# Attention phases of a decoder: earlier front of the next group, value projections moved into the next body, norm scaling moved to ScalarE, and one router moved within a dense MoE body

## The diff under test

In the attention phases the scaling of the norm, four VectorE instructions for a group (x minus mean, times rstd), becomes four ScalarE activations with a scale and a bias; VectorE makes the bias, minus mean times rstd, in one small instruction. The projection of keys moves one unit earlier (except in L2X) and behind the values, the projection of queries one unit earlier, and so does the spreading of keys; the reading of the projected keys on VectorE moves from the end of unit `units-lead+2` behind the sums of that unit. Both halves of the value projection, and their copies on ScalarE, leave the last unit of the body and come in the first unit of the next group's body. In L1F the router of the next group follows the transposes directly, and its VectorE steps start one tile earlier. In both dense MoE phases the activation and the product of hidden tile 1 leave the end of the body, where VectorE had waited for the last down projection, for the start of the next one.

```diff
@@ -69,8 +69,8 @@
     first = 0 if ph == L1F else 1
-    route = [2, 2, 2, 3, 3, 3, 3, 3, 3] if ph == L1F else list(range(3, 12))
-    return dict(stats=0, scale=first, turn=first + 1, router=first + 2, route=route, ranks=8,
+    route = [1, 1, 1, 2, 2, 2, 3, 3, 3] if ph == L1F else list(range(3, 12))
+    return dict(stats=0, scale=first, turn=first + 1, router=1 if ph == L1F else first + 2, route=route, ranks=8,
                 weights=4 if ph == L1F else 12)
@@ -105,7 +105,7 @@
         "x_updated": every_phase, "var_ready": every, "rstd_ready": every,
-        "xn_ready": every, "xnt_psum": every, "xnt_ready": every,
+        "xn_ready": every, "norm_shift": {ph: 1 for ph in ATT}, "xnt_psum": every, "xnt_ready": every,
         "ctx_landed": {L0X: 16, L1X: 16, L2X: 16, L3X: 16}, "ctx_values_landed": {L1X: 32, L2X: 16},
@@ -251,6 +251,7 @@
         rstd = sb("rstd", [P, 4])
+        shift = sb("shift", [P, TILES])
         res_shift = sb("res_shift", [P, TILES])
@@ -790,14 +791,15 @@
-            def spread_keys(a, front):
+            def spread_keys(a, front, heads=None):
...
                 m = 4 if a.dh == 8 else 10
-                if a.ph != L1X:
+                heads = range(a.hq) if heads is None else heads
+                if a.ph != L1X and heads[0] == 0:
                     eng.wait_ge(*at("kt_ready"))
                 sources = [a.ctxt[:, 0:NT]] if a.ph == L1X else [a.ctxt[:, 0:NT], kt] if a.ph == L2X else [kt]
-                for h in range(a.hq):
+                for h in heads:
                     for k, src in enumerate(sources):
@@ -807,7 +809,8 @@
                                                  ACT.Copy, scale=headmask[:, m + h:m + h + 1])
-                ins.then_inc(S["kbd_ready"].sem, 1)
+                if heads[-1] == a.hq - 1:
+                    ins.then_inc(S["kbd_ready"].sem, 1)
@@ -882,22 +885,40 @@
                 for u in range(units):
-                    if front and u == units - a.lead + 3:
+                    if ph == L2X and front and u == units - 2:
                         eng.wait_ge(*at("scores_psum", 2 * units))
-                        spread_keys(a, front)
+                        spread_keys(a, front, (0, 1))
                     eng.wait_ge(*at("scores_read", 2 * u + 2))
                     eng.activation(a.sc[u % 4], a.sc[u % 4], ACT.Exp).then_inc(S["exp_ready"].sem, 1)
+                    if front and u == units - a.lead + 1:
+                        eng.wait_ge(*front.at("norm_shift"))
+                        for t in range(TILES):
+                            ins = eng.activation(xn[:, t, :], xs[:, bass.ds(front.tile(t), 1), :]
+                                                 .rearrange("p a f -> p (a f)"), ACT.Identity,
+                                                 bias=shift[:, t:t + 1], scale=rstd[:, t:t + 1])
+                        ins.then_inc(S["xn_ready"].sem, 1)
                     if u >= 1:
...
                         turned(units - 1, late, None)
-                    if front and u == units - 1 and ph != L1X:
-                        v_hold(a, front, 0)
+                    if u == 0 and late and ph != L1X:
+                        v_hold(a, Front(ph, i, 0), 0)
+                        v_hold(a, Front(ph, i, 0), 1)
+                    if front and u == units - 2:
+                        if ph != L2X:
+                            eng.wait_ge(*at("scores_psum", 2 * units))
+                        spread_keys(a, front, (2, 3) if ph == L2X else None)
                     if u == 0 and ph == L0X:
...
                         eng.wait_ge(*at("xn_kept"))
+                    if front and u == units - a.lead and turns:
+                        ctxt_out(a, front.at, 0)
+                    if front and u == units - a.lead + 1:
+                        if turns == 2:
+                            ctxt_out(a, front.at, 1)
+                        xnt_out(ph, front.at)
                     if u == 1:
@@ -907,16 +928,7 @@
                         eng.wait_ge(*at("xn_moved_on"))
-                    if front and u == units - a.lead and turns:
-                        ctxt_out(a, front.at, 0)
-                    if front and u == units - a.lead + 1:
-                        if turns == 2:
-                            ctxt_out(a, front.at, 1)
-                        xnt_out(ph, front.at)
-                if front:
-                    if ph != L1X:
-                        v_hold(a, front, 1)
-                else:
+                if not front:
                     turned(units - 1, at, late)
@@ -962,11 +974,9 @@
                     hand_over()
-                    silu(1, front.at)
                     return
                 for f in range(1, tiles):
-                    if f >= 2:
-                        silu(f, at)
+                    silu(f, at)
                     if front:
@@ -1344,11 +1352,9 @@
                         turn_context(a, front.at, 0)
-                    if front and u == units - a.lead + 2 and ph != L1X:
-                        if ph == L0X:
-                            eng.wait_ge(*at("v_held", 2))
+                    if front and u == units - 3 and ph == L2X:
                         project_keys(a, front.at)
-                    if front and u == units - a.lead + 3 and ph != L1X:
+                    if front and u == units - 2 and ph != L1X:
                         project_queries(a, front.at)
@@ -1357,23 +1363,28 @@
                         turn(units - 1, late, None)
+                    if front and u == units - a.lead + 1:
+                        if turns == 2:
+                            turn_context(a, front.at, 1)
+                        if ph in (L0A, L3A):
+                            eng.wait_ge(*at("v_held", 2))
+                        turn_tokens(ph, front.at, turns)
+                    if u == 0 and late and ph != L1X:
+                        project_values(a, at, 0)
                     if front and u == units - 1:
...
                         values(units - 2 + u, late, None)
+                    if u == 0 and late and ph != L1X:
+                        project_values(a, at, 1)
+                    if front and u == units - 3 and ph in (L0A, L0X, L3A):
+                        if ph == L0X:
+                            eng.wait_ge(*at("v_held", 2))
+                        project_keys(a, front.at)
                     if u == 1 and late:
                         project_out(late)
-                    if front and u == units - a.lead + 1:
-                        if turns == 2:
-                            turn_context(a, front.at, 1)
-                        if ph in (L0A, L3A):
-                            eng.wait_ge(*at("v_held", 2))
-                        turn_tokens(ph, front.at, turns)
-                    if front and u == units - 1 and ph != L1X:
-                        project_values(a, front.at, 0)
-                        project_values(a, front.at, 1)
                 if front:
@@ -1910,6 +1921,8 @@
                     norm(front).then_inc(S["xn_ready"].sem, 1)
+                    STT(shift[:, :], mv[:, :, 0], -1.0, rstd[:, :], ALU.mult, ALU.mult)\
+                        .then_inc(S["norm_shift"].sem, 1)
                     mask_in(ph, front.at)
@@ -1966,13 +1979,17 @@
                         sums(units - 1, late, None)
+                    if front and u == units - 2 and ph != L2X:
+                        keys_in(ph, front.at)
                     if u == 2 and late:
...
                     if front and u == units - a.lead + 1:
-                        norm_scale(front).then_inc(S["xn_ready"].sem, 1)
-                    if front and u == units - a.lead + 2:
+                        eng.wait_ge(*front.at("rstd_ready"))
+                        STT(shift[:, :], mv[:, :, 0], -1.0, rstd[:, :], ALU.mult, ALU.mult)\
+                            .then_inc(S["norm_shift"].sem, 1)
+                    if front and u == units - 3 and ph == L2X:
                         keys_in(ph, front.at)
@@ -2097,12 +2114,11 @@
                     hidden(0, front.at)
-                    hidden(1, front.at)
                     return
...
                 for f in range(tiles):
-                    if f >= 2:
+                    if f >= 1:
                         hidden(f, at)
@@ -2114,8 +2130,6 @@
                     hidden(0, front.at)
-                    eng.wait_ge(*at("down_done", tiles))
-                    hidden(1, front.at)
                 add_out(i, at)

```

## The computation

```python
def _layernorm(x, axis=-1, eps=1e-05):
    m = jnp.mean(x, axis=axis, keepdims=True)
    v = jnp.var(x, axis=axis, keepdims=True)
    return (x - m) / jnp.sqrt(v + eps)
...
def _L0_attn_ref(x, Wq, bq, Wk, bk, Wv, bv, Wo, bo):          # 16 heads of 8, one key head
    q = apply_rope((x @ Wq + bq).reshape(B, T, H, D).transpose(0, 2, 1, 3))
    k = apply_rope((x @ Wk + bk)[:, None])[:, 0]
    v = x @ Wv + bv
    scores = jnp.einsum('bhtd,bsd->bhts', q, k) / jnp.sqrt(jnp.float32(D))
    scores = jnp.where(mask[None, None], scores, -jnp.inf)
    probs = jax.nn.softmax(scores, axis=-1)
    attn = jnp.einsum('bhts,bsd->bhtd', probs, v)
    return attn.transpose(0, 2, 1, 3).reshape(B, T, C) @ Wo + bo
...
def _L1_ffn_ref(x, gate_w, wg, wu, wd, sg, su, sd):            # 8 experts of 64, top 2, computed densely
    scores = jax.nn.softmax(xf @ gate_w.T, axis=-1)
    _, idx = jax.lax.top_k(scores, TOP_K)
    ...
    h = jax.nn.silu(g) * u
    y = jnp.einsum('nef,edf->ned', h, wd)
    routed = jnp.einsum('ned,ne->nd', y, cw)
    shared = jax.nn.silu(xf @ sg.T) * (xf @ su.T) @ sd.T
    return (routed + shared).reshape(B, S, D)
...
x = x + _L0_attn_ref(_layernorm(x), ...)
x = x + _L0_xattn_ref(ctx_2048, _layernorm(x), ...)            # 8 heads of 16, keys and values from the context
x = x + _L0_ffn_ref(_layernorm(x), ...)                        # sparse MoE, not touched
x = x + _L1_attn_ref(_layernorm(x), ...)                       # selective scan, not touched
x = x + _L1_xattn_ref(ctx_2048, _layernorm(x), ...)            # 8 heads of 16, keys and values are the context itself
x = x + _L1_ffn_ref(_layernorm(x), ...)                        # dense MoE
x = x + _L2_attn_ref(_layernorm(x), ...)                       # linear attention, not touched
x = x + _L2_xattn_ref(_layernorm(x), ctx_2048, ...)            # 16 heads of 8, 128 keys: context and own
x = x + _L2_ffn_ref(_layernorm(x), ...)                        # dense MoE, 8 experts of 176
x = x + _L3_attn_ref(_layernorm(x), ...)                       # as L0_attn, with a key head for each head
x = x + _L3_xattn_ref(_layernorm(x), ctx_2048, ...)            # not touched
x = x + _L3_ffn_ref(_layernorm(x), ...)                        # sparse MoE, not touched
```

## Baseline

| what | value |
|---|---|
| median of the runs | 7184.51 us (7166.8 to 7193.07) |
| profiled execution, its own time | 7173.45 us |
| span of the profile | 7171.6 us |
| busy TensorE matmul, VectorE, ScalarE, GpSimd | 74%, 64%, 38%, 30% of the span |
| mean granted TensorE clock | 0.832 of full speed |
| L0A | about 170 to 640 us |
| L0X | about 640 to 1200 us |
| L1X, then L1F | about 3170 to 3530 us, then to about 3950 us |
| L2X, then L2F | about 4330 to 5130 us, then to about 5830 us |
| L3A | about 5830 to 6320 us |

### Profiler output for the unedited kernel

One profiled execution on the slowest core, in us unless ns is written; L12 is line 12 of the kernel. 1 busy time (PEld: TensorE's weight loads), 2 busy tenths in 40 slices (PEclk: granted clock), 3 DMA queues, 4 the chain that ended last, 5 costly groups with the idle time before them and its releaser, 6 DMA issues.

```text
span 7171.6 us, 100996 instructions
## 1 busy us (share of the span) xinstructions
PE 5283.0 (74%) x32744; PEld 2887.2 (40%) x32744; DVE 4560.8 (64%) x9523; ACT 2724.6 (38%) x4375; POOL 2115.7 (30%) x1754
## 2 busy tenths in 40 slices
PE   0877776399677777766677776777799988765696
PEld 0444555255222222224333674544444444443232
DVE  2785555233599899988655567777666657865123
ACT  0444332133365666544333114555333334521232
POOL 0222111463355555542100002333200002311653
PEclk9887766699889998975588878888899988965897
DMA  7000100122100000001100000000000000010124
GB/s 267 0 0 16 31 26 11 42 66 73 33 0 0 0 0 0 0 17 41 25 0 0 0 0 14 12 9 12 3 0 0 0 30 0 0 62 14 52 65 115
DMA packets 182020, 185.45 MB, mean 26 GB/s; under 512 B 33321, under 2 KB 157050, under 8 KB 180868
## 3 DMA queue, kind: packets, MB, share of 16 engines
q1 hardware_dynamic: 163460, 145.93, 6.9%
q0 software_dynamic: 18432, 37.92, 1.6%
HBM read 141.67 MB, written 71.63 MB: 30 GB/s over the span
## 4 chain that ended last, share of the span: by engine, by line
issue 52%; PE 17%; POOL 14%; DVE 10%; SPq 2%; ACT 2%; DMA 1%; POOLq 0%; DVEq 0%; ACTq 0%
POOL work L668 4%; DVE work L2271 3%; POOL work L713 3%; PE banks L1744 3%; PE banks L1747 3%; POOL moe_x L748 3%; PE banks L1755 2%; PE banks L1186 2%; PE banks L1542 2%; PE banks L1604 1%; SPq L554 1%; POOL sel L668 1%; POOL rstd L674 1%; POOL moe_y L762 1%; PE banks L1699 1%
## 5 line engine op out<-in xcount | busy, mean ns | idle before, releaser
L713 POOL TENSOR_TENSOR work<-work 128x512 f32<-128x512 f32 x512 | 712.4, 1393 | 538.4 <-DVE work L2271 406.8
L1604 PE MATMUL banks<-work,squares 128*128 128x512 f32 x1024 | 619.3, 696 | 239.9 <-POOL work L713 237.5
L668 POOL TENSOR_TENSOR work<-work,att_small 128x1024 f32<-128x1024 f32 (+1 forms) x224 | 343.6, 1534 | 1144.1 <-DVE att_small L1955 1144.1
L2488 DVE TENSOR_TENSOR sel<-sel,banks 128x512 f32<-128x512 f32 (+1 forms) x320 | 194.0, 606 | 755.6 <-PE banks L1747 719.1
L674 POOL TENSOR_TENSOR rstd<-vare,power 128x4 f32<-128x4 f32 x144 | 145.0, 1007 | 1789.9 <-DVE vare L1854 1785.3
L877 ACT ACTIVATE work<-banks 128x1024 f32<-128x1024 f32 (+1 forms) x320 | 273.0, 853 | 867.1 <-PE banks L1294 867.1
L1294 PE MATMUL banks<-squares,work 128*128 128x128 f32 x1408 | 279.3, 354 | 301.0 <-POOL work L668 301.0
L1099 ACT ACTIVATE banks<-work,l1w 128x512 f32<-128x512 f32 x512 | 345.9, 688 | 287.8 <-DVE work L2271 285.7
L2086 DVE TENSOR_TENSOR work<-work,banks 128x512 f32<-128x512 f32 (+1 forms) x304 | 208.8, 687 | 359.8 <-ACT work L957 351.2
L1941 DVE TENSOR_REDUCE att_small<-banks 128x8 f32<-128x512 f32 (+1 forms) x512 | 348.8, 681 | 132.0 <-PE banks L1282 131.9
L1604 PEld LDWEIGHTS banks<-work,squares 128*128 128x128 f32 x1024 | 175.8, 206 | 615.0 <-POOL work L713 557.1
(11 more groups left out here) (361 smaller groups left out, 12374.5 us busy)
## 6 DMA issues: line engine op xcount, KB each, us to landing
moe_x<-in_blank SPq DMA_DIRECT2D x32, 645.0 KB, 10.1
work<-moe_x SPq DMA_DIRECT2D x64, 258.0 KB
work<-in_ctx SPq DMA_DIRECT2D x32, 512.0 KB, 3.8
moe_y<-in_blank SPq DMA_DIRECT2D x16, 512.0 KB, 9.3
sel<-in_ctx SPq DMA_DIRECT2D x32, 256.0 KB, 4.1
big<-in_ffn_l SPq DMA_DIRECT2D x1, 6144.0 KB, 20.8
big<-in_ffn_l SPq DMA_DIRECT2D x1, 5168.0 KB, 15.1
moe_y<-work,block_ids POOLq DMA_INDIRECT x320, 2.2
```

The source lines that it names most:

```text
L668: eng.tensor_tensor(e, e, over(att_small[:, 2 + u % 2, 0:a.n // a.keys], a.keys), ALU.mult)\
L713: eng.tensor_tensor(wk(16 + s % 2), wk(14 + s % 2), wk(18 + s // 2 % 2), ALU.mult)\
L1604: ins = mm(banks[:, MAMBA_Y + h, :], ident, wk(16 + h), start=n == 0, stop=n == D_STATE - 1)
```

## Measured

The kernel now needs 1.2% less time.

The changed kernel takes 7095.8 us as the median of four runs (7092.7 to 7098.3), against 7188.8 us for the kernel before in runs on the same chip. The ratio is 0.9882, with a 95% interval of 0.9863 to 0.9900: 1.2% faster, which is 85 us by the ratio and 93 us by the medians.

What follows compares the result with a forecast made beforehand. No engine was taken as full; waits and VectorE work in the attention phases were priced per group. Gains of 199 us less 16 lost made about 183, of which 150 was kept: 7035 us, range 6930 to 7140.

Steps and rivals of the forecast that it cites:

- In L1X VectorE leads; four scaling instructions off it, 28 us.: L1X: scaling leaves VectorE, busy 237 of 280 us; 1.8 us a group, nearly all gained, about 28 us in 16 groups.
- L0A and L3A: the wait of 3.4 us for keys goes, and 2 us of VectorE work, 48 us each.: L0A, L3A: key wait and VectorE work leave each group, capped by TensorE's busy time; 3 us a group, 48 us each.
- L0X: of the wait of 5.5 us for keys I take 3, 48 us.: L0X: VectorE's wait for projected keys shrinks by 3 us a group, as TensorE must still make them; 48 us gained.
- L2X: 1.7 us a group gained, 27 us.: L2X: 2.7 us of VectorE work leave each group, but VectorE waits for TensorE too; 1.7 us gained, about 27 us.
- L1F: zero.: L1F: TensorE's wait for normed tokens shrinks by perhaps half a microsecond, but the router waits for its copy; zero.
- L2F: 16 us lost.: L2F: tile 1's product, behind the residual addition and statistics, may hold TensorE 1 us a group; 16 us lost.
- The strongest way to the other side: value projections in the first unit delay the scores of the next units, 192 us.: Four phases with value projections: scores delayed 3 us a group, 192 us lost against 183; slower was given 0.06.
- The 7220 us named for this case: Whole kernel: time forecast if value projections delay the scores and the full L2F loss comes; slower was given 0.06.
- The 33 us held back from the sum: Whole kernel: of the summed gain of about 183 us only 150 was kept, allowing for waits that only move.

## Afterwards

### Why the prediction was right in direction and size, and where its reasons failed

The prediction gave 7035 us with a range of 6930 to 7140, and faster at 0.85. The kernel took 7095.8 us against 7188.8, a gain of 93 us where 150 had been forecast. The main cause of the gain is the move of the value projections out of the end of the body into the first unit of the next: with it alone undone the changed kernel took 7214.5 us, beside 7178.0 us for the kernel before in the same set of runs, so by the ratios (1.0038 and 0.9882) 112 us more than the whole change. Done alone on the kernel before it gave about 45 us (7129.5 us, ratio 0.9937). Two other parts gave clear gains of their own in the changed kernel: the earlier front in L0X (46 us come back when it is undone) and the place of the router in L1F (22 us). Of the three the prediction had counted on the earlier front alone, and for a wait that did not shrink; the values' move it had named only as a danger.

- **"In L1X VectorE leads; four scaling instructions off it, 28 us."** Failed, both in size and in sign: the phase became 12 us longer, 21.9 us a group instead of 21.1. VectorE was busy for 85% of the time, but taking 1.8 us a group from it did not shorten the group. With the scaling alone moved to ScalarE, L1X stayed at 21.1 us: VectorE got a new wait of 1.4 us a group for the output projection, 15.4 us in 11 groups where there had been none among its leading waits, beside the 1.4 us for the load of the mask that it had before. The whole kernel took 7170.1 us (ratio 0.9985, interval 0.9968 to 1.0002); with the scaling alone put back into the changed kernel, 7103.1 us (0.9898 beside 0.9882). The loss of L1X is the new order: the next group's transposes (1.06 us) and their copy on ScalarE (0.60 us) now stand ahead of the copy of the heads that the output projection needs, VectorE waits 2.3 us a group for it instead of 1.4, and for the load of the mask behind it 2.1 instead of 1.3. With that order and, in another phase, the router put back, L1X is at 21.1 us again. So the busiest engine's own work was not what set the group. Which chain does set the 21.1 us stays open.

- **"L0A and L3A: the wait of 3.4 us for keys goes, and 2 us of VectorE work, 48 us each."** The direction held, the term was too large (-30 and -20 us; the sum had also taken ten groups of 28 us, where a group took 29.5), and the two parts of the change that it counted on gave nothing. With the keys at their former place the phases are as short (610 and 460 us), and so they are with the scaling on VectorE (612 and 466 us). The values' move alone gives all of it: 644 to 610 us, and 484 to 460. Before, both halves of the value projection stood on TensorE between the scores of the next group's first unit and those of its second, and VectorE waited for the latter. With the values put back into the changed kernel VectorE waited 4.06 us for those scores in one group looked at, and 9.4 us a group for scores and keys together, against 6.1 with the move; the 3.3 us between them are about the difference of the periods (30.5 and 27.2 us). With the values moved alone on the kernel before, VectorE's wait for the scores fell by 0.8 us a group and that for the keys by 1.0 (33.7 to 23.9 us in 10 groups), though the keys had not moved. So a part of the wait for keys did go, but by the other step; how the values' place lengthened it was not isolated. The clock has a share in this: the gain lies in the groups in which TensorE's granted clock is low. A group of L0A took 27.3 us before and 27.1 with the values moved alone where the clock was 0.94, and 32.1 us at 0.77 before against 27.5 at 0.81 with the values moved. A half of the value projection took 1.09 us at a granted clock of 1.00 and 1.98 us at 0.50. The Trainium skill, "TensorE: Matmul & The Clock Gate", section "What's actually happening", says that TensorE's default state is the throttled 1.2 GHz and that activity releases it to 2.4 GHz. The 1.98 and 1.09 us agree with that.

- **"L0X: of the wait of 5.5 us for keys I take 3, 48 us."** The size was right, 44 us, and that was luck, for the mechanism was wrong: the wait for keys did not shrink, it is 69.8 us in 11 groups (6.3 each). What shrank were the waits for scores (77.1 us in 12 groups in 400 us before, 59.2 in 12 in 360 us after) and for the output projection (24.6 in 11 to 15.3 in 12). With the earlier front undone and all else kept, L0X goes from 510 back to 556 us. Its groups before took 30.5 us at a granted clock of 0.84 and then settled at 34.0 us and 0.70; with the earlier order they take 30.7 us at 0.83, and also at 0.72 in the kernel with the scaling on VectorE. The values' move is worth 20 us here when made alone, but beside the earlier front it costs 14: without it the changed kernel takes 496 us in this phase.

- **"L2X: 1.7 us a group gained, 27 us."** Failed in sign: 32 us lost, 59 us off the term, the largest single miss. One cause is shown in the changed kernel: the spreading of keys in two parts. With it in one piece again, and the front order of the other phases undone, L2X fell from 834 to 794 us, 8 us below the kernel before, and VectorE's wait for scores from 6.0 to 2.4 us a group. The values' move alone, on the kernel before, also costs 32 us (802 to 834). There the copy of the second half waits for TensorE on ScalarE, the exponential of the second half unit stands behind it, and VectorE waits 4 us a group for that exponential. The Trainium skill, "TensorE: Matmul & The Clock Gate", section "Architectural detail: the array is 16× 32×32, not 1× 128×128", says that ScalarE's queue is strictly first in, first out. The trace agrees: the exponential starts 0.02 us after the copy ends. But that the 32 us come from this wait is not shown: the kernel with 794 us has the same wait (39.5 us in 11 groups). Nor do the two costs add up: with the values back and the spreading still split L2X took 884 us, 50 more than with the values moved. How they play together is open.

- **"L1F: zero."** Failed: 30 us gained. With the router put back at its former tile (and L1X's order back) L1F went from 418 to 440 us, and TensorE's wait for the router's weights came back, 12.8 us in 11 groups. So 22 us are the router's place. The other 8 us were not isolated; VectorE's wait for the activations, which fell from 87.4 us in 10 groups (3620 to 3900) to 55.3 in 11, points to the new place of the second hidden tile, but that is argued and not shown.

- **"L2F: 16 us lost."** It lost none, 718 us in both kernels: the product of the second hidden tile cost nothing that showed at its new place.

- **"The strongest way to the other side: value projections in the first unit delay the scores of the next units, 192 us."** That came in the opposite form. In L0A and L3A the projections at their new place cost nothing that showed, and their leaving the end of the body is the main gain. In L2X the move made alone cost 32 us and in L0X, beside the earlier front, 14. The 7220 us named for this case do not follow from the terms either: 192 us against the sum of 183 leave 9 us over the 7184.5 of the kernel before, about 7194.

The total came within the range since the misses partly cancelled, which is luck. By the phases' lengths, which fell by 76 us together, the gains for L1X, L0A, L0X, L3A and L2X were set too high by 40, 18, 4, 28 and 59 us, those for L1F and L2F too low by 30 and 16, and L2A, untouched, lost 4: 107 us between the sum of 183 and 76. The 33 us held back from the sum covered a third of that.

### What to carry to other kernels

Ask of a filler piece of work not only which engine has time for it but what stands directly behind it in each engine's order. Here the same matmuls cost 24 to 48 us a phase ahead of the scores of the next group's second unit, and nothing that showed behind them, in L0A and L3A. Try such a move both alone and undone: in L2X and L0X the sign of what it was worth depended on the rest of the order. A wait that appears is not yet a loss: in L2X the same wait of 4 us a group for an exponential stood in one kernel with 834 us and in another with 794. Before pricing relief of the busiest engine, look for waits of it over a whole group; in L1X VectorE, 85% busy, waited for a load in each group, and of 1.8 us less work 1.4 us became a new wait for the output projection. Look at single groups of a phase at different granted clocks: where the period goes with the clock, TensorE's order is the first thing to suspect.

### What the runs showed of the hardware

- The period of one unchanged body went with the granted clock: 27.3 us at 0.94 and 32.1 us at 0.77 in L0A, 30.5 us at 0.84 and 34.0 us at 0.70 in L0X, with the same number of matmuls and the same VectorE work. Whether the clock made the group longer or the longer group lowered the clock, these figures alone do not tell. The order of the work changes how much the two go together: with the values alone moved L0A took 27.1 us at 0.94 and 27.5 at 0.81, but 25.95 us at 0.93 and 29.2 at 0.77 with the whole change; with the earlier front L0X took 30.7 us at 0.83 in one kernel and at 0.72 in another.
- In L0A TensorE was less busy in the short groups of the kernel before (21.5 of 27.3 us) than in the long ones (26.8 of 32.1 us) for 294 and 293 matmuls: the matmuls themselves took longer, and the group grew by 4.8 us where they grew by 5.3.
- Scaling a 128x128 f32 tile took 482 or 483 ns on ScalarE in L0A, L1X and L2X; on VectorE it took 517 ns in L1X, 724 in L0A and 729 in L2X. The four of a group follow each other with some overlap and keep ScalarE busy for 1.7 us (18.2 us in 11 groups) and VectorE for 1.8 to 2.7 (23.7 us in 13 groups of L1X, 29.4 in 11 of L2X). On which of them it ran made no difference to the kernel clear of the noise.
